# A fused graph layer with a gated feed-forward network: the normalising pass in every batch, six tiles gathered from x, chunks cut so that a partition holds seven neighbouring rows

### What does this kernel compute?

```python
def reference(x, src, dst, edge_weight, ...):     # x 12500 x 256, 212500 edges sorted by dst, float32
    # first half: message passing over the edges
    n = layernorm(x)
    msgs = edge_weight[:, None] * n[src]
    agg = segment_sum(msgs, dst, num_segments=12500)
    h = (1.0 + eps[0]) * n + agg
    x = x + relu(h @ w1 + b1) @ w2 + b2
    # second half: shared MLP plus the best two of four experts
    n = layernorm(x)
    all_out = experts_mlp(n, eW1, eb1, eW2, eb2, eW3, eb3)
    shared = shared_mlp(n, sW1, sb1, sW2, sb2, sW3, sb3)
    topv, topi = top_k(softmax(n @ gW + gb), 2)
    gated = sum(take(all_out, topi) * softmax(topv))
    return x + shared + gated
```

### Which lines change?

Each batch takes a chunk until all 14 are done (batches 0 to 13; before, the last was in batch 18). `RAW` falls from 7 to 6, so GpSimd waits for all chunks ahead of tile 6, and there are 20 batches instead of 23. A chunk keeps its 896 rows, but a partition takes seven neighbouring ones, so that its part of a load or a store is one stretch of 7 KB and not seven of 1 KB. Chunk 3 is loaded ahead of the packed weights, not behind them.

```diff
-RAW = 7
+RAW = 6
...
-    assert T % R == 0 and RING < CHUNKS <= FIRST + 2 * (RAW - 1) and RAW <= 2 * PEEL and R < 2 * PEEL
+    assert T % R == 0 and RING < CHUNKS <= FIRST + GROUPS * (RAW - 1) and RAW <= 2 * PEEL and R < 2 * PEEL
...
         def chunk_of(a, c):
-            return a.rearrange("(c r p) d -> p c r d", p=P, r=R)[:, c]
+            return a.rearrange("(c p r) d -> p c r d", p=P, r=R)[:, c]
...
         def chunk_in(n):
 
-            j = n - FIRST
-            c = n if j < 0 else FIRST + 2 * (j // GROUPS) + j % GROUPS
-            return c if (j < 0 or j % GROUPS < 2) and c < CHUNKS else None
+            return n if n < CHUNKS else None
...
-            load_chunk(sp, 1)
-            load_chunk(sp, 2)
+            for c in range(1, 4):
+                load_chunk(sp, c)
             for n in range(9):
                 sp.dma_start(wpk[:, part(WCOLS, n, 9)], packed[:, part(WCOLS, n, 9)]).then_inc(weights_landed, 16)
-            for c in range(3, RING):
+            for c in range(4, RING):
                 load_chunk(sp, c)
```

### Where does the old version spend its time?

How to read it: one execution, slowest core, us unless ns; L and a number is a source line. 1 busy time by engine, 2 the same in 40 slices (tenths; PEclk the granted TensorE clock), 3 DMA queues, 4 the chain that set the end, 5 groups by cost and what they waited for, 6 DMA issues and landing times.

```text
span 2165.1 us, 47922 instructions
## 1 busy us (share of the span) xinstructions
PE 1870.2 (86%) x13411; PEld 1733.5 (80%) x13411; DVE 1294.8 (60%) x5987; ACT 532.5 (25%) x1818; POOL 1575.3 (73%) x1671
## 2 busy tenths in 40 slices
PE   2777899988898888989888988889988889898898
PEld 2766888888888888888788888888888888887787
DVE  6887566665556555655555555655556555555554
ACT  3344422222222212222222222221222222221213
POOL 7755777777777777777777777777777777777772
PEclk9876999999898998998998889998899989899989
DMA  9864444444444444444444444444444444444441
GB/s 345 271 204 120 121 127 126 120 127 124 121 127 120 126 119 127 120 126 119 127 124 122 124 122 126 119 127 119 127 119 126 125 121 126 119 127 119 126 120 52
DMA packets 150516, 287.42 MB, mean 133 GB/s; under 512 B 32048, under 2 KB 97200, under 8 KB 150480
## 3 DMA queue, kind: packets, MB, share of 16 engines
q0 software_dynamic: 79728, 217.82, 34.8%
q1 hardware_dynamic: 49776, 48.09, 6.9%
q10 hardware_dynamic: 20976, 21.10, 3.1%
HBM read 261.20 MB, written 25.69 MB: 133 GB/s over the span
## 4 chain that ended last, share of the span: by engine, by line
POOL 48%; PE 23%; issue 19%; DVE 4%; DMA 3%; ACT 2%; POOLq 1%; SPq 1%; ACTq 0%; DVEq 0%
POOL rows L282 48%; PE p_agg L599 10%; PE p_C L730 3%; DMA rows<-xn,idx 2%; PE p_A L876 2%; PE p_B L724 2%; DVE bst L362 1%; PE p_A L873 1%; PE p_A L871 1%; PE p_D L849 1%; DMA agg<-in_x 1%; ACT agg L480 1%; DVE sel L582 1%; PE p_B L721 1%; PE p_F L647 1%
## 5 line engine op out<-in xcount | busy, mean ns | idle before, releaser
L282 POOL DMA_INDIRECT rows<-xn,idx x1525 | 1443.8, 947 | 472.0 <-issue 449.6
L599 PEld LDWEIGHTS p_agg<-sel,rows 128*128 128x128 f32 x6644 | 854.2, 209 | 264.8 <-issue 194.2
L599 PE MATMUL p_agg<-sel,rows 128*128 128x64 f32 x6644 | 873.3, 293 | 204.5 <-DMA rows<-xn,idx 108.2
L582 DVE TENSOR_SCALAR sel<-iota_f,relc,wc 128x64 f32<-128x64 f32 x1502 | 365.7, 340 | 42.6 <-DVE grank L807 24.9
L750 ACT ACTIVATE s1T<-p_B,wpk 128x128 f32<-128x128 f32 x196 | 61.4, 364 | 652.9 <-PE p_B L724 652.9
L730 PE MATMUL p_C<-xn2T,wpk 128*128 128x128 f32 x1568 | 211.2, 293 | 0.0
L730 PEld LDWEIGHTS p_C<-xn2T,wpk 128*128 128x128 f32 x1568 | 203.8, 210 | 0.0
L282 POOL DMA_INDIRECT rows<-in_x,src_i x119 | 113.1, 950 | 59.0 <-issue 33.4
L757 ACT ACTIVATE e1T<-p_C,wpk 128x128 f32<-128x128 f32 x392 | 112.0, 368 | 132.4 <-PE p_C L730 132.4
L724 PE MATMUL p_B<-xn2T,wpk 128*128 128x128 f32 x784 | 124.3, 307 | 0.0
L876 PE MATMUL p_A<-wpk,h2T 128*128 128x256 f32 x392 | 121.7, 441 | 0.0
(11 more groups left out here) (112 smaller groups left out, 2204.1 us busy)
## 6 DMA issues: line engine op xcount, KB each, us to landing
rows<-xn,idx POOLq DMA_INDIRECT x1525
xn<-agg ACTq DMA_DIRECT2D x14, 896.0 KB, 5.4
xnt<-xn SPq DMA_DIRECT2D x98, 128.0 KB
xt<-in_x SPq DMA_DIRECT2D x98, 128.0 KB
out<-y SPq DMA_DIRECT2D x98, 128.0 KB
agg<-in_x ACTq DMA_DIRECT2D x9, 896.0 KB, 8.6
agg<-in_x SPq DMA_DIRECT2D x5, 896.0 KB, 15.0
rows<-in_x,src_i POOLq DMA_INDIRECT x119
```

The costliest lines, as they stand in the source:

```text
L282: nc.gpsimd.indirect_dma_start(rows[:, st.par, k, :], None, table, bass.IndirectOffsetOnAxis(at, 0)).then_inc(rows_landed[b], 16)
L582: last = nc.vector.tensor_scalar(sel[:, g, n, :], iota_f[:], edge_node_of(st, g, k), edge_weight_of(st, g, k), ALU.is_equal, ALU.mult)
L599: last = nc.tensor.matmul(bank_[:, c * WIN:(c + 1) * WIN], rows[:, st.par, K0[g] + k, c * P:(c + 1) * P], sel[:, g, k, :], start=(k == 0), ...
```

### How long did it take before?

| | |
|---|---|
| time, median of 3 runs | 2170.88 us (2170.73 to 2178.2) |
| the profiled execution, its time | 2166.89 us |
| its span | 2165.1 us |
| PE busy | 1870.2 us (86%) |
| DVE busy | 1294.8 us (60%) |
| ACT busy | 532.5 us (25%) |
| POOL busy | 1575.3 us (73%), 1,661 indirect gathers |
| gathers from `in_x`, through `src_i` | 119 |
| gathers from `xn`, through `idx` | 1,525 at 947 ns |
| chain that ended last | POOL 48%, PE 23%, issue 19% |

### What was expected?

GpSimd's steady gather pace was taken to bound the kernel, its start set by VectorE's and TensorE's slots; about 10 us (middle of 8 and 12) for fewer statistics, nothing for packets, gave 2161 us, 80% range 2149 to 2172 us.

### What happened to the run time?

The edit hardly moved the run time (-0.41%).

The changed kernel takes 2162.99 us, median of 20 runs (2161.26 to 2171.68); beside it the kernel before takes 2172.24 us, also of 20 (2167.08 to 2178.55). The ratio is 0.9959, 95% interval 0.995 to 0.9968: 0.41% or 8.9 us faster. Single executions scatter by several us, so one profile against another is not the whole difference: the profiled executions have spans of 2165.1 us before and 2161.3 us after, 3.8 us apart. The profiled execution of before took 2166.89 us, less than any of its twenty times; that of the changed kernel took 2163.07 us, near its median.

What follows compares the result with a forecast made beforehand.

Steps and rivals of the forecast that it cites:

- From the end of the pass on GpSimd sets the time, and what moves the start of its steady pace arrives at the end: GpSimd after the pass: 321 gathers in 400 us, one every 1.246 us; an earlier start arrives at the end in full.
- Ending the wait of 13.16 us for the last store is not worth 12.9 us, since GpSimd waits for TensorE again behind it: GpSimd before the first gather from xn: at 253.48 us it waits again, so VectorE's and TensorE's slots set the start.
- A tile less with statistics is worth 8 to 12 us: VectorE and TensorE slots up to slot 24: one tile with row statistics less, taken as about 10 us sooner.
- The lower figure: Chain of the kernel before: tile with statistics 29.95 us, next without 21.96 us, a difference of 8.0 us.
- The upper figure: VectorE loses three batches: 17 row statistics, 5.6 us, and moments, Newton steps and gaps estimated at as much again.
- The chunks move ahead, which costs VectorE some 9 us early, and later groups give it back: VectorE up to slot 9: chunks move four earlier, some 9 us more work, which later slots give back.
- The forecast that the last chunk would be stored about when GpSimd comes to tile 6: End of the pass: chunks moved earlier, so the last store should come about when GpSimd reaches tile 6; no size given.
- I count nothing for the longer packets: DMA queues: longer packets may relieve them somewhat; counted as nothing in the forecast time.
- The strongest way to slower: Full early DMA queues: four chunks more by slot 9 need 19 us, giving 2180 us; slower by over 0.5%: chance 0.06.

### Why was the prediction right, and where its sum was not?

The time forecast, 2161 us, was 2 us off; the gain forecast, about 10 us, was measured as 8.9 us (ratio 0.9959). The direction and the place were right. That the size came out so close was luck: one term was counted at about twice its worth and another at nothing.

In what follows the pass is the layer norm of x that is stored as xn, a raw tile is one gathered from x itself, and the groups of gathers are counted from 0, three to a tile: group 15 is the first of tile 5, and group 29, the last of tile 9, is where GpSimd's steady pace begins.

**The main cause.** The gain is, in two parts of about the same size, one raw tile less and the longer packets, and the new chunk order lets the first of them through. With the seventh raw tile put back into the changed kernel the ratio to the kernel before was 0.9982 instead of 0.996: one raw tile less is worth about 0.2%, some 5 us. With packets of 1 KB put back it was 0.9984: the long packets are worth about 0.2% too. Each difference is uncertain by some 0.0017, so each may be anything from about 1 to 8 us; against the first profile of the changed kernel they are 2.9 and 3.0 us at the start of group 29. With chunk 3 loaded behind the weights again the ratio was 0.9975 (0.996 to 0.9989) and group 29 came 1.4 us later, so the load order may have a small share. The new chunk order alone, added to the kernel before, gave 0.9999, nothing. But with the old order put back into the changed kernel it was 1.0037, because GpSimd then stood idle 46.64 us at tile 6 for the last chunk. So the order pays nothing by itself; it moves the end of the pass far enough ahead for one raw tile to be dropped, and the long packets make up for part of the work that it crowds into the first groups.

**"From the end of the pass on GpSimd sets the time, and what moves the start of its steady pace arrives at the end."** This held. It makes one gather every 1.25 us and never waits over 0.3 us between 260 and 2110 us, in every kernel. The start, first gather of group 29, moved from 253.48 to 243.82 us. In this pair of profiles only 4.7 us of it reached the last gather (2124.21 and 2119.50 us), since gathers in the second one took 950 ns and not 947 ns, 1,525 times; 3.8 us reached the end. A second profile of the changed kernel had the start at 251.79 us, for a reason given at the end, so the 9.66 us of this pair are not the gain; the gain is the 8.9 us from twenty times of each kernel.

**"Ending the wait of 13.16 us for the last store is not worth 12.9 us, since GpSimd waits for TensorE again behind it."** This held. In the kernel before, the chain that ended last has no gather in it between 60 and 300 us: it runs through VectorE, TensorE and ScalarE, past the time in which GpSimd stood waiting. With the chunk order alone the wait was gone and the ratio was 0.9999; GpSimd then waited 5.09 us for TensorE where it had not, and 5.71 us for VectorE where it had waited 4.23 us. That run also moved work into the first groups, so the 0.9999 by itself is a sum of both. (The prediction spoke of group 24; the gather of group 29 waits for the 24th group, which is number 23.)

**"A tile less with statistics is worth 8 to 12 us."** This term was too large; with the seventh raw tile put back the ratio gives some 5 us and the profile 246.72 - 243.82 = 2.9 us. The lower figure, 8 us, was read from the kernel before as the difference of two neighbouring tiles of the chain, 29.95 us with statistics and 21.96 us without, and put down to statistics. The tile with them was slow for another reason as well. TensorE's matmuls in the timeline of PE, in that tile and then in a tile with row statistics of the changed kernel:

```profile
186.54 5.22 PE L599 MATMUL p_agg<-sel,rows 128*128 128x64 f32 x24
```

```profile
158.56 2.79 PE L597 MATMUL p_agg<-sel,rows 128*128 128x64 f32 x24
```

The chain of before has, of the two tiles that were subtracted:

```profile
194.42 2.27 PE p_C L730 x16
...
207.11 5.23 issue
...
216.17 2.62 PE p_agg L599 x24
...
220.19 1.80 PE p_C L730 x16
...
231.86 2.45 issue
```

and two windows of before and of after (length, busy time of PE, PEld, DVE, ACT and POOL, PEclk, DMA share, GB/s) show the granted clock:

```profile
186.00:191.00 5.00, 5.00 (x24) 4.82 (x23) 1.42 (x8) 0.42 (x2) 2.03 (x3) 0.50 0.17 53
```

```profile
158.00:162.00 4.00, 4.00 (x34) 3.95 (x33) 2.35 (x12) 0.42 (x2) 0.22 (x1) 0.97 0.17 51
```

The same 24 matmuls took 5.22 us in the slow tile, 2.79 us in the tile with statistics after the change, and 2.62 us by the chain in the next tile of before. From the transposes to the end of `p_C` the slow tile took 196.69 - 182.39 = 14.3 us, the tile behind it 221.99 - 212.34 = 9.6 us, and the tile with statistics after the change 164.53 - 154.97 = 9.6 us. So 4.7 us of the 8.0 us were TensorE's clock, at the lower of its two levels (1.2 and 2.4 GHz) in that stretch. By the Trainium skill, TensorE: Matmul & The Clock Gate, What's actually happening, the lower level is the default and activity releases it. The trace agrees as far as it goes: TensorE had waited 4.38 us ahead of the slow tile and 5.75 us ahead of the fast one, both began at a granted clock of 0.50 and both came back to 1.00 while TensorE worked, the fast one by about 162 us and the slow one only by about 196 us. The length of the wait doesn't tell them apart, and why one took so much longer is not shown. What is left of the 8.0 us, 3.3 us, is close to the difference between TensorE's waits ahead of its transposes with and without a batch of row statistics on VectorE: 5.23 - 2.45 = 2.8 us before and 5.75 - 2.44 = 3.3 us after. The upper figure added up VectorE's busy time, 5.6 us and as much again, which is 11.2 us and was taken as 12; VectorE is not what TensorE waits for all the time, and its share of a batch is partly hidden behind TensorE.

**"The chunks move ahead, which costs VectorE some 9 us early, and later groups give it back."** This held. The chunk order alone made the first gather of group 15 start at 125.44 us instead of 118.11 us, 7.3 us later; from there to group 29 it took 126.9 us instead of 135.4 us, so all of it came back, and 1.2 us more. Some of that is TensorE's clock, which was at its lower level longer in the profile of before: 0.66 and 0.79 against 0.91 and 0.92 from 140 to 160 and from 160 to 180 us. With long packets the early cost is 9 to 10 us: group 15 started at 110.48 us with the old order put back and at 119.72 and 120.18 us in the two profiles of the changed kernel. The forecast that the last chunk would be stored about when GpSimd comes to tile 6 was cautious: its store was issued at 135.6 us, the stores of that stretch took 4.4 us to land (median), and GpSimd came to tile 6 at 150.7 us.

**"I count nothing for the longer packets."** This was the missing term. They are worth about 0.24%. The DMA part of the profile from 0 to 250 us (queue, packets, MB, share of the 16 engines), of before:

```profile
q10 hardware_dynamic: 20976, 21.10, 26.4%
q1 hardware_dynamic: 10600, 12.42, 14.9%
```

and of the changed kernel:

```profile
q10 hardware_dynamic: 3312, 21.10, 22.7%
q1 hardware_dynamic: 6768, 12.42, 13.9%
```

For the same 21.10 MB the queue with the stores and nine of the chunk loads held the engines 56.8 us instead of 66.0 us (22.7% and 26.4% of 250 us), 14% less. With nothing but the packets of 1 KB put back it held them for 25.9%, and a second profile of the changed kernel has 22.1%, so the packets alone make 12 to 15%. Both queues together gave back 11.8 us in a stretch where, between 20 and 60 us, the engines were full (shares of 1.06 and 1.04 before, 1.04 and 1.01 after), and the first gather of group 15 started 3.2 to 3.7 us earlier than with 1 KB packets. By the Trainium skill, DMA: Bandwidth & Descriptors, Why small descriptors are slow, each packet costs about 3 cycles beside one for every 32 bytes. An estimate from that page is 35 cycles for 1 KB and 227 for 7 KB, 7% less for the same bytes; the trace has the same sign and about twice the size, and the measurement decides.

**The strongest way to slower** was that full queues would hold up the early groups by 19 us. Something of it was real: putting the 1 KB packets back into the changed kernel, with a DMA share of 1.06 from 20 to 60 us, delayed group 15 by 3.2 to 3.7 us. The 7.3 us by which the chunk order alone delayed group 15 in the kernel before hold VectorE's additional chunk statistics as well; how much of them the queues made is not shown. In the changed kernel, where the packets and the load order work against it, group 15 started 1.6 and 2.1 us later than before.

### What carries over to other kernels?

The longest wait of the engine that sets the pace may be slack: before pricing it, look at what would stop that engine next, and whether the chain that ended last runs through it. Here a kernel without the wait of 13.16 us took the same time, and the chain ran past it. When two neighbouring stretches of a chain are subtracted to price a piece of work, compare the same instruction in both first; if 24 matmuls take 5.22 us in one and 2.79 us in the other, the difference is not the work's. And where DMA engines are full, the length of a transfer's contiguous runs is a term of the sum and not a side effect.

### What was not expected of the hardware?

The same kernel can start its steady pace 8 us later in one execution than in another, and what differs between the two profiles is TensorE's clock. The changed kernel was profiled twice; the first gather of group 29 came at 243.82 us and at 251.79 us. Two windows of the second profile (columns as above):

```profile
120.00:140.00 20.00, 11.67 (x46) 10.69 (x47) 14.52 (x67) 8.86 (x22) 6.14 (x7) 0.50 0.38 138
...
180.00:200.00 20.00, 15.74 (x79) 15.06 (x80) 10.02 (x49) 2.88 (x11) 10.33 (x11) 0.57 0.26 69
```

and the same windows of the first profile:

```profile
120.00:140.00 20.00, 12.15 (x73) 11.17 (x74) 14.68 (x68) 9.85 (x26) 7.62 (x9) 0.64 0.40 139
...
180.00:200.00 20.00, 18.96 (x135) 17.71 (x136) 10.02 (x45) 6.60 (x15) 11.58 (x13) 0.86 0.36 102
```

From 120 to 140 us the granted clock was 0.50 in the second and 0.64 in the first, with 46 and 73 matmuls done, and from 180 to 200 us it was 0.57 and 0.86, with 79 and 135. The two tiles of node work that begin in or just ahead of these stretches took 29.4 and 26.4 us in the second profile and 25.9 and 23.0 us in the first, some 7 us together. The end differs too: from the last gather to the end of the span it took 46.5 us in the second profile and 41.8 us in the first, with 24 matmuls at 5.35 us and at 2.86 us in the last tiles. A difference of this size between two kernels can't be read from one profile each; here the ratios of many runs decided, and the start of group 15, which agreed within 0.5 us between the two profiles of the same kernel.

Longer contiguous runs, 7 KB in place of 1 KB, took 12 to 15% off the time that the DMA engines were held for the same 21.10 MB.
